# Attention loop of a two-layer kernel: transposes of the probabilities ahead of the weighting with v

**Trace summary.** How to read it: one execution, slowest core, us unless ns; L and a number is a source line. 1 busy time by engine, 2 the same in 40 slices (tenths; PEclk the granted TensorE clock), 3 DMA queues, 4 the chain that set the end, 5 groups by cost and what they waited for, 6 DMA issues and landing times. The chain is left out here.

```text
span 3359.3 us, 51694 instructions
## 1 busy us (share of the span) xinstructions
PE 3268.2 (97%) x18998; PEld 2066.9 (62%) x18998; DVE 2558.8 (76%) x3135; ACT 2144.8 (64%) x2835; POOL 807.0 (24%) x732
## 2 busy tenths in 40 slices
PE   6999999999999999999999999999999988999999
PEld 3555555555555555555555555555588877777787
DVE  6788888888888888888888888887533356665665
ACT  5677777777777777777777777776222224562564
POOL 1222222222222222222222222221111112442333
PEclk8999999999999999999999999999999999999999
DMA  2000000000000000000000000000200001212110
GB/s 84 6 2 1 2 2 1 2 1 2 1 1 2 1 2 1 2 2 1 2 1 2 2 1 2 1 1 1 76 26 25 12 1 32 45 26 63 26 41 36
DMA packets 33542, 45.13 MB, mean 13 GB/s; under 512 B 12320, under 2 KB 25120, under 8 KB 32160
## 3 DMA queue, kind: packets, MB, share of 16 engines
q1 hardware_dynamic: 33312, 42.00, 4.4%
HBM read 24.82 MB, written 4.59 MB: 9 GB/s over the span
## 5 line engine op out<-in xcount | busy, mean ns | idle before, releaser
L773 DVE SCALAR_TENSOR_TENSOR h1l<-p,h1h 128x1024 fp32r<-128x1024 f32 x1024 | 1205.8, 1219 | 268.8 <-ACT h1h L702 268.4
L702 ACT ACTIVATE h1h<-p 128x1024 fp32r<-128x1024 f32 x1024 | 995.0, 1023 | 494.5 <-PE p L608 494.4
L854 POOL TENSOR_TENSOR xr<-col_x,col_y 128x512 bf16<-128x512 bf16 x512 | 533.9, 1043 | 1773.7 <-PE p L608 1701.6
L620 PE MATMUL ring<-h1h,w2h 128*128 128x512 f32 x2048 | 861.7, 421 | 0.3 <-ACT h L708 0.3
L622 PE MATMUL ring<-h1h,w2l 128*128 128x512 f32 x2048 | 801.6, 391 | 0.0
L621 PE MATMUL ring<-h1l,w2h 128*128 128x512 f32 x2048 | 800.6, 391 | 0.0
L781 DVE TENSOR_SCALAR h<-ring,small 128x512 f32<-128x512 f32 x1024 | 718.2, 742 | 27.6 <-PE ring L622 27.6
L708 ACT ACTIVATE h<-ring,small 128x512 f32<-128x512 f32 x1024 | 704.6, 690 | 20.6 <-PE ring L622 18.0
L620 PEld LDWEIGHTS ring<-h1h,w2h 128*128 128x128 f32 x2048 | 384.0, 188 | 493.1 <-issue 428.3
L632 PE MATMUL sim<-h,small 128*32 128x512 f32 x4096 | 545.5, 605 | 0.0
L622 PEld LDWEIGHTS ring<-h1h,w2l 128*128 128x128 f32 x2048 | 384.8, 188 | 88.4
(11 more groups left out here) (227 smaller groups left out, 2900.3 us busy)
## 6 DMA issues: line engine op xcount, KB each, us to landing
raw<-in_w SPq DMA_DIRECT2D x16, 512.0 KB, 4.5
xs<-in_x SPq DMA_DIRECT2D x4, 1024.0 KB, 8.9
ao<-in_qkw SPq DMA_DIRECT2D x16, 256.0 KB, 4.7
qhl_r<-qlo SPq DMA_DIRECT2D x16, 256.0 KB, 4.0
khh<-khh SPq DMA_DIRECT2D x16, 256.0 KB, 4.9
kll<-kll SPq DMA_DIRECT2D x16, 256.0 KB, 4.9
out<-xs SPq DMA_DIRECT2D x16, 256.0 KB, 2.0
ow<-in_ow SPq DMA_DIRECT2D x1, 1024.0 KB, 14.2
```

The source lines that it names most:

```text
L620: nc.tensor.matmul(o, w2h[:, :], h1h[:, u, cols], start=True, stop=False)
L702: nc.scalar.activation(h1h[:, 2 * (s % 2) + jb, :], p1[:, jb, :], ACT.Relu).then_inc(hi_done, 1)
L773: nc.vector.scalar_tensor_tensor(out=h1l[:, u, :], in0=p1[:, jb, :], scalar=0.0, in1=h1h[:, u, :].bitcast(fp32), op0=ALU.max, op1=ALU.subt ...
L854: nc.gpsimd.tensor_tensor(xr[:, s % 2, :, :], col_x[:, r % 2, m, :][:, None, :].to_broadcast([P, HH // 2, WW]), col_y[:, r % 2, m, :][:, : ...
```

**Starting point.**

- time, median of 3: 3360.21 us (3359.93 to 3361.33)
- profiled execution, its time / span: 3361.14 / 3359.3 us
- PE (TensorE matmul) busy: 3268.2 us, 97%
- DVE (VectorE) busy: 2558.8 us, 76%
- ACT (ScalarE) busy: 2144.8 us, 64%
- POOL (GpSimd) busy: 807.0 us, 24%
- L1307 PE transposes, 1024: 138.0 us, idle before them 13.8 us, of it 8.0 us for POOL pr L1584
- L1584 POOL normalising, 128: 144.2 us, 1126 ns each
- L1532 DVE maximum, 128: 156.5 us, 1223 ns each

**Reference program.**

```python
xn = (xg - mean) * jax.lax.rsqrt(var + EPS)
xn = xn.reshape(b, c, T) * gn_w[None, :, None] + gn_b[None, :, None]
qkv = jnp.einsum('oc,bct->bot', qkv_w, xn) + qkv_b[None, :, None]
qkv = qkv.reshape(b * N_HEADS, 3 * ch, T)
q, k, v = jnp.split(qkv, 3, axis=1)
scale = 1.0 / math.sqrt(math.sqrt(ch))
weight = jnp.einsum('bct,bcs->bts', q * scale, k * scale)
weight = jax.nn.softmax(weight.astype(jnp.float32), axis=-1).astype(qkv.dtype)
a = jnp.einsum('bts,bcs->bct', weight, v).reshape(b, c, T)
hout = jnp.einsum('oc,bct->bot', proj_w, a) + proj_b[None, :, None]
return (xn + hout).reshape(b, c, h, w)
```

**Patch.** In each step of the loop, TensorE's transposes of unit `v - 2` are issued directly behind the scores of unit `v`, and in odd steps the weighting comes behind the transposes. The other engines' programs are the same.

```diff
                         scores(b, v)
                         if v == 1:
                             values_of(b, 7)
+                        if v >= 2:
+                            turn(b, v - 2)
                         if v >= 5 and v % 2 == 1:
                             weighted(b, (v - 5) // 2, 0)
                             weighted(b, (v - 5) // 2, 1)
-                        if v >= 2:
-                            turn(b, v - 2)
                         if v % 16 in MAKE_AT and v // 16 < HP - 1:
                             make(b * HP + v // 16 + 1, MAKE_AT[v % 16])
```

**Estimate beforehand.** The prediction took TensorE to bound the last stage's main loop. 38 pairs x 0.9 us of new wait = 34 us, less about 4 us, made 30 us slower: 3390 us, range 3377 to 3401.

**After the run.** The kernel now needs 0.88% more time.

The changed kernel took 3390.41 us (median of 4, 3389.15 to 3391.97), the kernel before beside it 3360.77 us: ratio 1.0088, 95% interval 1.0070 to 1.0105. It is slower by about 30 us. The profiled execution has a span of 3387.7 us against 3359.3 us, 28.4 us more.

A forecast was written before the change was run, and what follows sets the result against it.

The forecast's parts named there:

- The wait comes back in every pair: Last stage, pairs without a projection: the next maximum follows scores behind the delayed weighting, so 0.9 us is never caught up.
- A projection covers the wait: Where a projection stands between even transposes and odd scores, its first two thirds take 2.10 us and cover the wait.
- The price of one pair: TensorE stands before the odd step's transposes from 2997.81 to about 2998.75, until normalising ends: 0.9 us.
- The number of full pairs: Pairs without a projection, each paying the wait: 19 per image, 38 in all, 38 x 0.9 = 34 us.
- waits that were there already: Set against the loss, together with small gaps around weighting that the new order may close: about 4 us.
- The way to the other side: Early odd transposes close TensorE's gaps in every pair, normalising is ready in time: 3352 us; faster by over 0.2%: 0.04.

**Why the prediction was right.**

The forecast was 3390 us; measured were 3390.41 us.

**The cause.** The loop on TensorE goes in pairs of an even and an odd step. In a pair without a projection for the next head pair, TensorE stands for 1.00 us before the transposes of the odd step (the odd transposes) until GpSimd has normalised their probabilities, because the 1.9 us of weighting that used to fill this time now comes behind them. Over the last stage this wait grew from 8.0 to 36.6 us, and the profiled span by 28.4 us. Normalising is late because its reciprocal stands on VectorE behind the maximum of scores that TensorE has yet to make: it starts at 3011.66, though the sum was there at 3008.56. With this reciprocal alone put ahead of the maximum, and TensorE's new order kept, the time fell from 3390.41 to 3365.03 us; the same edit in the kernel before made no measurable difference (3358.96 against 3360.57 us). With GpSimd normalising only half of the columns, 0.43 us less, the pair became 0.42 us shorter.

The Trainium skill states in "PSUM — Partial Sum Buffer", section "Engine vs sequencer instructions", that VectorE, ScalarE and GpSimd work their queues strictly first in, first out, and that TensorE's matmuls start in program order. The trace agrees for TensorE and VectorE: TensorE was idle for 1.00 us with weighting next in its program, whose operands had been copied in earlier steps, and the reciprocal waited 3.1 us behind the maximum with its operand complete.

**The wait comes back in every pair.** The forecast said that it is not caught up, since the next maximum hangs on scores that follow the delayed weighting. The trace shows this as a cycle with a period of 6.92 us instead of 5.79; all 24 plain pairs (no projection, and nothing else in them) have it.

**A projection covers the wait.** The forecast said that a projection ahead of the odd scores leaves no wait. The 24 pairs with a projection kept their times: 23 of them together changed by -0.4 us, and the one that grew, by 1.6 us, grew as much in a run with TensorE's order of before.

**The price of one pair was too small.** The forecast took 0.9 us, from the place where weighting used to start to the end of normalising. A plain pair is 1.13 us longer. The wait itself was sized rightly: from the start of the even step's maximum it was 1.83 us to weighting in the kernel before (2995.98 to 2997.81) and is 2.77 us to the odd transposes now (3003.40 to 3006.17), 0.94 us more. The rest is behind the odd transposes, where the forecast had nothing: from their start, the scores followed in 0.85 us (2999.71 to 3000.56), and weighting follows in 1.03 us (3006.17 to 3007.20). The profile names nothing that TensorE waits for there, so the cause of these 0.18 us is open.

```profile
2999.71 1.09 PE L1307 MATMUL pp_<-const,pr 128*128 128x128 f32 x8
...
3000.56 0.48 PE L1292 MATMUL ps<-khh,qhl_r 128*128 128x512 f32 x1
```

**The number of full pairs was too large, and the two errors met.** The forecast paid the price 38 times and set about 4 us against it for waits that were there already. Two of the 38 are the last pair of each image; from their start to the next image's first scores, and to the end of the kernel, both kernels take the same time within 0.2 us. Of the other 36, 24 pay in full, 27.1 us. Twelve had been held up before as well, and their old wait takes up part or all of the new one: six pay 0.5 us, two 0.1 us, and four became 0.5 us faster. In these four, GpSimd splits weights (1.04 + 2.38 us) between the normalising of the odd and of the next even unit; in the kernel before, the even transposes waited 1.56 us for that, and now weighting stands between the odd transposes and the even scores and covers most of it (0.41 us are left). The sum is 27.1 + 3.1 + 0.2 - 2.0 = 28.4 us where the forecast had 30. At the measured 1.13 us, 38 pairs would have cost 43 us, and about 14.5 us, not 4, would have had to be set against it. The mechanism was right; that the sum came out within 1 us of the measured time was luck.

**The way to the other side** was that early transposes close gaps and that normalising, pulled forward with them, is ready in time. Normalising was not pulled forward: from the start of the maximum it takes 1.60 us to start in both kernels. Only when the program made it early, with the reciprocal moved and ScalarE copying both halves of the even units' tiles, did the same order of TensorE give 3348.60 us, 0.37% under the kernel before (0.23% to 0.51%). That gain lies in the twelve pairs that had been held up before, not in the plain ones; since the kernel before was not run with both moves, it is not shown that the order has a part in it.

**What the forecast did not see** is a second limit just under the first. With only the reciprocal moved ahead of the maximum, the pairs stopped at 6.30 us, waiting 0.41 us for VectorE's copy out of the one transposed buffer, queued behind the same maximum. It does not show in the measured outcome, since normalising ends later: with the copies alone moved to ScalarE the time stayed at 3389.11 us. The Trainium skill, "Perfetto Trace Analysis", section "Optimization Strategy", says that a gap repeating on the engine that should be saturated can mean too few buffers for the next tile. The trace fits this for the second limit only, though no run had a second buffer; the 1.00 us gap that repeats in the changed kernel is a place in a queue.

**What to carry to other kernels.**

Work that an in-order engine does between two dependent pieces is cover for the other engines' latency; before moving it, find the moment at which the next piece's operand is ready, and count the steps that have no other cover. When that operand is late, look at what its producer stood behind in its own queue: here a reciprocal with a finished operand waited 3.1 us behind a maximum whose operand was yet to be made. After the first wait is removed, expect the next one close below it (here pairs of 6.30 us, 0.51 us above the old period), and try each removal alone as well as both.

**What the runs showed that was not expected.**

- The four pairs with a split of weights on GpSimd became faster in the slower kernel (7.44 to 6.93 us): weighting, moved behind the odd transposes, covers most of the split there. A longer period is not needed for it: with the reciprocal and the copies moved as well, these pairs take 5.79 us.
- The 128 x 512 normalising took 0.69 us against 1.12 us for 128 x 1024 on GpSimd, more than half.
- One pair with a projection took 12.29 instead of 10.69 us. TensorE waits 2.06 us in this pair, in both kernels; in the changed one the granted clock was then 0.67 on average from 3129.5 to 3133.5, between its levels of 1.2 and 2.4 GHz, and the kernel before stayed at 1.00. With TensorE's order of before and only the reciprocal moved, this pair also took 12.24 us, so it does not belong to the change; the traces do not show why the clock fell behind this wait in some executions only.
